# An LSTM of 128 steps: gates in two PSUM banks for pairs of steps, 256-column matmuls, another start and another end

**Profile.** One profiled execution on the slowest core, in us unless ns is written; L12 is line 12 of the kernel. 1 busy time (PEld: TensorE's weight loads), 2 busy tenths in 40 slices (PEclk: granted clock), 3 DMA queues, 4 the chain that ended last, 5 costly groups with the idle time before them and its releaser, 6 DMA issues.

```text
span 731.0 us, 27799 instructions
## 1 busy us (share of the span) xinstructions
PE 707.0 (97%) x12096; PEld 318.2 (44%) x12096; DVE 398.1 (54%) x1324; ACT 241.6 (33%) x690; POOL 1.6 (0%) x8
## 2 busy tenths in 40 slices
PE   6999999999999999999999999999999999999964
PEld 1333444444444444444444444444444444444421
DVE  4787546555455555545555555554545555455533
ACT  3556753233232323323233332323323233332211
POOL 0000000000000000000000000000000000000000
PEclk8999999999999999999999999999999999999987
DMA  9950000000000000000000000000000000000000
GB/s 334 412 202 16 10 17 17 17 10 17 17 8 14 14 7 14 14 14 7 14 14 7 14 14 14 7 14 14 7 14 14 14 8 14 14 7 14 17 9 14
DMA packets 13043, 26.02 MB, mean 36 GB/s; under 512 B 1488, under 2 KB 9808, under 8 KB 11984
## 3 DMA queue, kind: packets, MB, share of 16 engines
q1 hardware_dynamic: 12816, 25.24, 9.3%
q10 hardware_dynamic: 192, 0.26, 0.1%
HBM read 17.10 MB, written 8.39 MB: 35 GB/s over the span
## 4 chain that ended last, share of the span: by engine, by line
PE 92%; DVE 4%; ACT 2%; DMA 1%; issue 1%; ACTq 0%; DVEq 0%
PE z L161 92%; DMA bias_raw<-in_bias 1%; ACT ifo L241 1%; DVE hT_hi L395 1%; DVE cT L377 1%; ACT tanhcT L247 1%; DVE c L375 1%; DVE c L370 1%; DVE ig L372 0%; ACTq L235 0%; ACT z L250 0%; DVEq L381 0%; DVEq L374 0%; DVE hT_lo L401 0%; DVE hT L397 0%
## 5 line engine op out<-in xcount | busy, mean ns | idle before, releaser
L370 DVE TENSOR_TENSOR c<-ifo,c 128x128 f32<-128x128 f32 x128 | 37.3, 292 | 252.7 <-ACT ifo L241 252.7
L241 ACT ACTIVATE ifo<-z 128x256 f32<-128x256 f32 x128 | 49.2, 384 | 344.7 <-PE z L161 344.7
L161 PE MATMUL z<-wh_hi,hT_hi 128*32 128x512 f16 x1936 | 127.0, 382 | 11.4 <-DVE hT_hi L395 10.5
L161 PE MATMUL z<-wh_hi,hT_lo 128*32 128x512 f16 x1936 | 128.7, 387 | 0.0
L161 PE MATMUL z<-wh_lo,hT_hi 128*32 128x512 f16 x1936 | 128.7, 387 | 0.0
L161 PE MATMUL z<-wx_hi,x_hi 128*32 128x512 f16 x1936 | 125.5, 379 | 0.0
L161 PE MATMUL z<-wx_lo,x_hi 128*32 128x512 f16 x1936 | 125.5, 379 | 0.0
L161 PE MATMUL z<-wx_hi,x_lo 128*32 128x512 f16 x1936 | 125.5, 379 | 0.0
L161 PEld LDWEIGHTS z<-wh_hi,hT_hi 128*32 128x32 f16 x1936 | 40.6, 96 | 95.5 <-DVE hT_hi L395 68.7
L250 ACT ACTIVATE z<-bias_raw,scl 128x512 f32<-128x512 f32 x121 | 81.2, 672 | 0.5 <-DVE scl L356 0.5
L247 ACT ACTIVATE tanhcT<-cT 128x128 f32<-128x128 f32 x128 | 39.9, 312 | 125.0 <-DVE cT L377 125.0
(11 more groups left out here) (48 smaller groups left out, 351.6 us busy)
## 6 DMA issues: line engine op xcount, KB each, us to landing
x_all<-in_xT SPq DMA_DIRECT2D x16, 512.0 KB, 18.1
out_y<-y SPq DMA_DIRECT2D x64, 128.0 KB, 1.7
wx<-in_wx SPq DMA_DIRECT2D x4, 1024.0 KB, 11.2
wh<-in_wh SPq DMA_DIRECT2D x4, 1024.0 KB, 19.0
bias_raw<-in_bias ACTq DMA_DIRECT2D x4, 64.0 KB, 6.4
hT<-in_h0T SPq DMA_DIRECT2D x1, 64.0 KB, 13.4
```

The source lines that it names most:

```text
L161: mm = pe.matmul(z[u][j * B:(j + 1) * B, :], stationary[:, cols + kc * B:cols + (kc + 1) * B], moving[:, kc * W + j * G:kc * W + (j + 1) * ...
L241: nc.scalar.activation(ifo[:, 0:2 * HS], z[u][:, 0:2 * HS], ACT.Sigmoid, scale=unscale).then_inc(if_ready, 1)
L370: nc.vector.tensor_tensor(c[:, :], ifo[:, HS:2 * HS], c[:, :], ALU.mult).then_inc(fc_ready, 1)
```

**Old kernel.**

| what | value |
|---|---|
| time, median of 3 | 732.22 us |
| the profiled execution's own time | 732.81 us |
| its span in the profile | 731.0 us |
| PE busy, matmuls | 707.0 us (97%), x12096 |
| PEld busy, weight loads | 318.2 us (44%), x12096 |
| DVE busy | 398.1 us (54%) |
| ACT busy | 241.6 us (33%) |
| chain that ended last | PE 92%, DVE 4%, ACT 2%, DMA 1%, issue 1% |
| mean of one fp16 matmul | 379 to 387 ns |
| mean of one fp16 weight load | 96 to 99 ns |
| granted TensorE clock, 8 to 20 us / 20 to 690 / 690 to 712 / 712 to 731 | 0.72 / 1.00 / 0.84 / 0.75 |
| moved by DMA, 8 to 36 us | 411 to 412 GB/s |

**Reference program.**

```python
def _L0_cond_ref(x, h0, Wx, Wh, b):
    xz = jnp.einsum('ntd,dk->ntk', x, Wx) + b
    c0 = jnp.zeros_like(h0)
    def step(carry, xz_t):
        prev_h, prev_c = carry
        z = xz_t + prev_h @ Wh
        ai, af, ao, ag = jnp.split(z, 4, axis=1)
        i = jax.nn.sigmoid(ai)
        f = jax.nn.sigmoid(af)
        o = jax.nn.sigmoid(ao)
        g = jnp.tanh(ag)
        next_c = f * prev_c + i * g
        next_h = o * jnp.tanh(next_c)
        return ((next_h, next_c), next_h)
    _, hs = jax.lax.scan(step, (h0, c0), jnp.swapaxes(xz, 0, 1))
    return jnp.swapaxes(hs, 0, 1)
x = x + _L0_cond_ref(x, cond_1024, L0_cond_Wx, L0_cond_Wh, L0_cond_b)
```

**Modification.** PSUM: instead of one bank for each step there are eight banks, z[0] for i,f and z[1] for g,o, and each holds two steps side by side (256 columns each). The weights' columns are ordered to match, o last. A matmul now moves 256 columns, so a product over all four gates is 32 matmuls instead of 16. The h products are ordered so that i,f are complete (zif_done) before the last two products of g,o. ACT waits for zif_done for i,f and for z_done for g and o, and seeds two banks after every second step instead of one after each. The weights are loaded in 8 pieces each, the bias is the first load, already broadcast in memory, and the first five steps of x come in a load of their own. One more step is done in f32 (N32 = 8). TensorE multiplies zeros four times more into the last opened bank. In the last 24 steps, which are unrolled, the x products from step T - 20 on are done five sixths at a time, so that they last until step T - 3.

```diff
-    N32 = 7
+    N32 = 8
...
-    PIECE = 1024
+    PIECE = NS * HG
...
+    TAIL = 3 * U
+    SPREAD = 18
...
-        z = [ctx.enter_context(nc.psum_tensor(f"z{i}", [P, G], fp32)) for i in range(U)]
+        z = [[ctx.enter_context(nc.psum_tensor(f"z{i}_{n}", [P, 2 * HG], fp32)) for i in range(U // 2)]
+             for n in ("if", "go")]
...
-            load_x(0)
+            sp.dma_start(bias_raw[:, :], bias).then_inc(bias_loaded, 16)
+            sp.dma_start(x_all[:, 0:AHEAD * XC], xT[:, 0:AHEAD, :]).then_inc(x_first, 16)
             for n in range(2):
-                for kc in range(KC):
-                    sp.dma_start(w32[n][:, kc * W:(kc + 1) * W], (wx, wh)[n][:, kc, :]).then_inc(w_loaded[n][kc], 16)
+                for p in range(NP):
+                    s = slice(p * PIECE, (p + 1) * PIECE)
+                    sp.dma_start(w32[n][:, s], (wx, wh)[n][:, s]).then_inc(w_loaded[n][p], 16)
                 if n == 0:
                     sp.dma_start(hT[:, :], h0T).then_inc(h0_loaded, 16)
+                    sp.dma_start(x_all[:, AHEAD * XC:XM * XC], xT[:, AHEAD:XM, :]).then_inc(x_loaded[0], 16)
...
-            def product_kc(u, stationary, moving, cols, kc, last):
+            def product_kc(u, n, stationary, moving, cols, kc, last):
+
                 for j in range(NS):
-                    mm = pe.matmul(z[u][j * B:(j + 1) * B, :], stationary[:, cols + kc * B:cols + (kc + 1) * B],
-                                   moving[:, kc * W + j * G:kc * W + (j + 1) * G], start=False,
-                                   stop=last and kc == KC - 1, skip_group_check=True)
+                    first = (n * KC + kc) * PIECE + j * HG
+                    mm = pe.matmul(z[n][u // 2][j * B:(j + 1) * B, u % 2 * HG:(u % 2 + 1) * HG],
+                                   stationary[:, cols + kc * B:cols + (kc + 1) * B], moving[:, first:first + HG],
+                                   start=False, stop=last and kc == KC - 1, skip_group_check=True)
                 return mm
...
-            def x_part(t, u):
-                pe.wait_ge(seeded, t + 1)
-                pe.wait_ge(xs_lo, split_count(t))
-                product(u, x_hi, w_hi[0], u * XC, False)
-                product(u, x_hi, w_lo[0], u * XC, False)
-                product(u, x_lo, w_hi[0], u * XC, False)
+            def x_unit(u, i):
+
+                n = i // 3
+                if i % 3 == 0:
+                    product(u, n, x_hi, w_hi[0], u * XC, False)
+                elif i % 3 == 1:
+                    product(u, n, x_hi, w_lo[0], u * XC, False)
+                else:
+                    product(u, n, x_lo, w_hi[0], u * XC, False)
+
+            def x_part(t, u, first=0, count=6):
+                if first == 0:
+                    pe.wait_ge(seeded, seed_count(t))
+                    pe.wait_ge(xs_lo, split_count(t))
+                for i in range(first, first + count):
+                    x_unit(u, i)
 
             def h_part(t, u):
                 pe.wait_ge(hi_ready, t - N32 + 1)
-                product(u, hT_hi, w_hi[1], 0, False)
-                product(u, hT_hi, w_lo[1], 0, False)
+                for n in range(2):
+                    product(u, n, hT_hi, w_hi[1], 0, False)
+                product(u, 0, hT_hi, w_lo[1], 0, False)
                 pe.wait_ge(lo_ready, t - N32 + 1)
-                product(u, hT_lo, w_hi[1], 0, True).then_inc(z_done, 1)
+                product(u, 0, hT_lo, w_hi[1], 0, True).then_inc(zif_done, 1)
+                product(u, 1, hT_hi, w_lo[1], 0, False)
+                product(u, 1, hT_lo, w_hi[1], 0, True).then_inc(z_done, 1)
...
-            for i in range(U):
-                for j in range(NS):
-                    mm = pe.matmul(z[i][j * B:(j + 1) * B, :], zeros[:, 0:B], zeros[:, 0:G], start=True, stop=True)
-                mm.then_inc(opened, 1)
+            for n in range(2):
+                for k in range(U // 2):
+
+                    for i in range(5 if n == 1 and k == U // 2 - 1 else 1):
+                        for j in range(NS):
+                            mm = pe.matmul(z[n][k][j * B:(j + 1) * B, :], zeros[:, 0:B], zeros[:, 0:2 * HG],
+                                           start=True, stop=True)
+                    mm.then_inc(opened, 1)
...
-            for u in range(U):
-                h_part(T - U + u, u)
-                if u + AHEAD < U:
-                    x_part(T - U + u + AHEAD, u + AHEAD)
+
+            done = 6 * (T - 2 - SPREAD + AHEAD)
+            for t in range(T - TAIL, T):
+                h_part(t, t % U)
+                if t < T - 2 - SPREAD:
+                    x_part(t + AHEAD, (t + AHEAD) % U)
+                elif done < 6 * T:
+                    for i in range(done, done + 5):
+                        x_part(i // 6, i // 6 % U, i % 6, 1)
+                    done += 5
...
             def gates(t, u, unscale):
+                first = u % 2 * HG
+                act.wait_ge(zif_done, t + 1)
+                nc.scalar.activation(i_f[:, :], z[0][u // 2][:, first:first + HG], ACT.Sigmoid,
+                                     scale=unscale).then_inc(if_ready, 1)
                 act.wait_ge(z_done, t + 1)
-                nc.scalar.activation(ifo[:, 0:2 * HS], z[u][:, 0:2 * HS], ACT.Sigmoid,
-                                     scale=unscale).then_inc(if_ready, 1)
-                nc.scalar.activation(g[:, :], z[u][:, 3 * HS:4 * HS], ACT.Tanh, scale=unscale).then_inc(g_ready, 1)
-                nc.scalar.activation(ifo[:, 2 * HS:3 * HS], z[u][:, 2 * HS:3 * HS], ACT.Sigmoid,
+                nc.scalar.activation(g[:, :], z[1][u // 2][:, first:first + HS], ACT.Tanh,
+                                     scale=unscale).then_inc(g_ready, 1)
+                nc.scalar.activation(o[:, :], z[1][u // 2][:, first + HS:first + HG], ACT.Sigmoid,
                                      scale=unscale).then_inc(o_ready, 1)
...
-                    seed(u, s_both[1])
+                    if u % 2 == 1:
+                        act.wait_ge(o_ready, it * U + u + 1)
+                        for n in range(2):
+                            seed(n, u // 2, s_both[1])
```

More of the change, by code:

```diff
@@ L18, in lstm_residual_kernel @@
     P, T, XC = xT.shape
-    NS, G = bias.shape
+    G = bias.shape[1]
+    NS = 4
     B = P // NS
@@ L22, in lstm_residual_kernel @@
     HS = G // 4
+    HG = G // 2
     C = 2
@@ L33, in lstm_residual_kernel @@
     NXA = NA // XM
-    PIECE = 1024
+    PIECE = NS * HG
     NP = KC * W // PIECE
+    TAIL = 3 * U
+    SPREAD = 18
     TINY = 2.0 ** -48
     EXPONENT = 0x7F800000
-    W_ROOM = [2.0 ** -14, 2.0 ** -14 * W]
+    W_ROOM = [2.0 ** -14, 2.0 ** -14 * 2 * PIECE]
     X_ROOM = 2.0 ** -14 * XM * XC
@@ L59, in lstm_residual_kernel @@
         g = sb("g", [P, HS])
-        ifo = sb("ifo", [P, 3 * HS])
+        i_f = sb("i_f", [P, 2 * HS])
+        o = sb("o", [P, HS])
         ig = sb("ig", [P, HS])
@@ L69, in lstm_residual_kernel @@
         hT_lo = sb("hT_lo", [P, KC * B], fp16)
-        w_magn = [sb(f"w{n}_magn", [P, KC]) for n in "xh"]
+        w_magn = [sb(f"w{n}_magn", [P, NP // 2]) for n in "xh"]
         x_magn = sb("x_magn", [P, NX])
@@ L86, in lstm_residual_kernel @@
         bias_loaded = sem("bias_loaded")
-        w_loaded = [[sem(f"w{n}_loaded{kc}") for kc in range(KC)] for n in "xh"]
+        w_loaded = [[sem(f"w{n}_loaded{p}") for p in range(NP)] for n in "xh"]
+        x_first = sem("x_first")
         x_loaded = [sem(f"x_loaded{n}") for n in range(NX)]
@@ L94, in lstm_residual_kernel @@
         seeded = sem("seeded")
+        zif_done = sem("zif_done")
         z_done = sem("z_done")
@@ L123, in split_count, with seed_count @@
         def split_count(t):
-            return 1 + (t - N32 + 1) // C
+            return 1 + (t - N32) // C
+        def seed_count(t):
+            return U + 2 * ((t - U) // 2 + 1)
         block = ctx.enter_context(nc.Block())
@@ L164, in product_kc, with product @@
                 return mm
-            def product(u, stationary, moving, cols, last):
+            def product(u, n, stationary, moving, cols, last):
                 for kc in range(KC):
-                    mm = product_kc(u, stationary, moving, cols, kc, last)
+                    mm = product_kc(u, n, stationary, moving, cols, kc, last)
                 return mm
-            def x_part(t, u):
-                pe.wait_ge(seeded, t + 1)
-                pe.wait_ge(xs_lo, split_count(t))
-                product(u, x_hi, w_hi[0], u * XC, False)
-                product(u, x_hi, w_lo[0], u * XC, False)
-                product(u, x_lo, w_hi[0], u * XC, False)
+            def x_unit(u, i):
[6 more added lines that the diff above has]
+                    product(u, n, x_lo, w_hi[0], u * XC, False)
@@ L192, in _ @@
-            pe.wait_ge(x_loaded[0], 16)
-            for kc in range(KC):
-                pe.wait_ge(w_loaded[0][kc], 16)
+            for n in range(2):
[5 more added lines that the diff above has]
```

(94 more changed lines are left out.)

**Estimate beforehand.** The prediction took TensorE's matmuls to bound the kernel. Gains of 8 (about 100 steps), 5 (18 steps), 6 (last steps) and 3 us (start) sum to 22 to 23 us, giving 709 us, 8 in 10 between 695 and 738.

**Outcome.** The edit cost 9.5% of the run time.

The changed kernel takes 801.76 us (median of 4 runs, 800.74 to 803.68) where the kernel before takes 732.08 us (median of 4, 730.92 to 733.24): a ratio of 1.0955, 95% interval 1.0928 to 1.0982. It is slower by almost 10%.

The account below looks back on a forecast made before the run.

Parts of the forecast that it names:

- I add 3 ns for each of 24 more groups: 5.27 us.: TensorE's step: six products need 5.20 us; groups of four matmuls double from 24 to 48, making it 5.27 us.
- About 100 steps at 0.07 to 0.08 give 8 us: Steps bound by TensorE: each goes from 5.34 to 5.27 us, a gain of 8 us over about 100 steps.
- The way to a slower kernel that the prediction named: Doubled weight loads fail to hide behind 107 ns matmuls; group 120 ns, step 5.8 us, kernel about 765 us; slower 0.16.
- Reading i,f early: In each step's recurrence: i,f read while g,o are still multiplied takes 0.28 us off, leaving 5.06 us.
- The x products spread over the last steps: Last four steps: x products left until two steps before the end cut 26.17 us to about 4 x 5.06, gaining 6 us.
- The 18 steps with five sixths of an x product: Steps near the end: they run at the recurrence and gain 18 x 0.28 = 5 us.
- The start: Before and in the first steps: smaller, earlier loads and more zeros gain 4 to 5 us, net 3 after the f32 step.
- The one more step in f32: At the start: one more step done in f32 costs some 1.7 us of the gain there.

Follow-up runs that it names:

- the kernel with five products: The changed kernel with TensorE's loop written out and the product of x_hi with wx_lo left out in the fp16 steps: 691.09 us (one run).

**Why the prediction was wrong: the columns were counted, the instructions were not.**

The forecast was 709 us, faster by 3%; the kernel took 801.76 us, slower by 9.5%.

**The main cause: the loop's body no longer stays with TensorE.** A matmul of 256 columns needs as many instructions as one of 512, so the 8 steps of the loop went from 1,536 matmuls and weight loads to 3,072. In the trace of the kernel before, the last packet of instructions within the loop comes at 201.5 us, in its first iteration, and the next at 679.9 us, for the code behind the loop. In the changed kernel packets come to the end, 206 instead of 28, and at each of nine jumps back TensorE stands still: a step with a jump takes 10.5 us instead of 5.24, 47 us in all. Some 32 us of these are the long waits at the jumps; in others the granted clock is at half behind the wait. With the loop written out as straight code and nothing else changed the kernel took 747.3 us, 54 us less. With the kernel before and its 512-column matmuls kept, but 16 steps in the loop's body instead of 8, the pauses appeared by themselves: five jumps at 3.6 to 4.5 us each, 751.8 us against 731.7. And the kernel before with its matmuls halved in width and nothing else took 849.1 us.

**The second part: in straight code too, instructions come too slowly for this stream.** One packet holds 256 instructions; 384 in a step of 5.24 us ask for one in 3.49 us, and they came at 3.74 in the kernel with the loop written out. Its steps took 5.64 us in the mean, with 48 short pauses in the middle of products, and counted in instructions these stand whole packets apart. With one of three x products left out, 320 instructions in a step of 5.05 us, a packet in 4.03 us was enough, the pauses were gone and the kernel took 691.1 us; the same kernel with its loop took 734.1, by the jumps alone. The two parts together are about the whole miss: without the 54 us of the loop, and with the 115 steps from 8 to 122 at 5.24 us (38 us less), the kernel would stand at about 709 us. This is an estimate from the two kernels' steps; no run shows it.

**The failed step: "I add 3 ns for each of 24 more groups: 5.27 us."** The prediction made a step out of its columns at 2.4 GHz and an overhead for each group of four matmuls, and took it for the time of all 100 steps. As the price of an undisturbed step that is right: those took 5.24 us, and a group 109 ns. What it put at nothing, without a reason, is the bringing of the doubled instructions. The two numbers to ask for it were at hand: the page before had only 28 packets for 24,192 executed matmuls and loads, which points to a loop's body that is not fetched again, and the change doubles that body. "About 100 steps at 0.07 to 0.08 give 8 us" became 76.6 us lost in 80 steps of the loop.

**The way to a slower kernel that the prediction named was not the one.** It feared that the weight loads would no longer hide behind matmuls of 107 ns, that a group would take 120 ns and a step 5.8 us. They hide: half products followed each other at 0.436 us, 109 ns a group. The changed kernel's mean step of 5.77 us away from the jumps comes near the feared 5.8 by another cause, the pauses.

**Reading i,f early: right.** The recurrence was forecast at 5.06 us a step; it is 5.05 wherever TensorE does not set the pace, in the last steps and in the kernel with five products. It could not pay in the loop, as TensorE waits there for instructions and not for h.

**The x products spread over the last steps: right for the last four, about half for the steps ahead of them.** Four steps were to go from 26.2 us to about 4 x 5.06, a gain of 6 us; from step 123 to step 127 they went from 27.9 to 20.3 us, 7.5 less, as the clock stays at its full level up to the last matmul. The 18 steps with five sixths of an x product were to gain 5 us; fifteen of them, steps 108 to 122, gained 2.4 us (80.2 to 77.8), since the first ones still took up to 5.6 us for want of instructions and only the later ones the forecast 5.05. The four steps ahead of them lost 2.1 us.

**The start: right in its sum.** 3 us net were forecast, and at step 8 the changed kernel was 2.4 us ahead (80.79 against 83.16 us). The x products began 3.1 us earlier and ran at the full clock at once, where before the granted clock was 0.72 between 8 and 20 us, so that the first h product began 5.3 us earlier (4 to 5 were forecast); but about half of that was lost again, to the last pieces of Wh and to the work on the weights that ACT and DVE had not yet done. The one more step in f32 was to cost 1.7 us: from step 7 to step 8 the changed kernel took 6.74 us instead of 5.33, 1.4 more, and the seven steps before them took 1.3 us less (42.5 against 43.9), for a reason that no run separates.

**What is open.** Why packets came no faster is not shown: between 170 and 600 us the mean was one in 3.64 us in the changed kernel and 3.74 in the one with its loop written out, while each packet's own time on its queue was only 1.1 us and the DMA engines were 5% busy in the loop. Between 1,536 matmuls and loads, which stayed, and 2,560, which did not, nothing was tried. The two kernels with an x product left out and the one with 16 steps in its body were run once each; their effects, 56, 43 and 20 us, are far above the 3 to 7 us by which the runs of one kernel lay apart here.

**What to carry to other kernels.**

Before matmuls are made narrower or a body longer, count instructions as well as columns: how many stand in the loop's body, and how many microseconds the stream leaves for 256 of them. If the number of instruction packets on the page is far below the number of executed instructions over 256, the loop stays with the engine now, and a change that makes its body longer can lose that at once. Straight code can stall too: here a stream that asked for a packet in 3.49 us did, one that asked for a packet in 4.04 us did not, and nothing between was tried. "Issue" in TensorE's waits, in the middle of a product without a semaphore, is the sign of it, and that such pauses stand whole packets apart confirms it.

**What the runs showed of the hardware.**

- Instructions come in packets of 16,384 bytes with 256 instructions each (7,680 instructions fewer were 30 packets fewer), so 64 bytes for one. The Trainium skill, page "Vector Engine (DVE) Microarchitecture Reference", section "1.2 Instruction fetch and dispatch (NX sequencer)", states this width for its engine; on TensorE the runs agree.
- A loop body of 1,536 matmuls and loads on TensorE was fetched once; bodies of 2,560 and 3,072 were fetched in every iteration. A step with a jump took longer than one without by 3.9 us in the mean (16 steps of 512-column matmuls), 4.2 (2,560), 5.3 (the changed kernel) and 7.7 (the old banks with narrow matmuls).
- In straight code, 256-column matmuls with a load each paused 48 times in 747 us, each time at the edge of a packet of instructions; packets came every 3.74 us where the matmuls could have used one in 3.49.
- The pause at a jump has a second price: after it the granted clock was at half for a while, behind 7 of 9 jumps in the changed kernel and behind all 11 in the kernel with the old banks and narrow matmuls (there 0.76 in the mean over 7 us, and a product took 1.7 us instead of 0.88). With the loop written out the clock stayed at 1.00 from 5 us to 745.
- 256-column matmuls on four column groups ran at 109 ns a group with all weight loads hidden, at the full clock, while PEld was busy 82% of the span.
